# Row maxima of the softmax stage taken in 18 of a group's 20 steps, ten of 48 two groups ahead

## The diff under test

The maxima of a group are in 48 pieces. Ten of them are now taken in steps 16 to 19 of the group two ahead of theirs (2 or 3 a step), the other 38 in steps 0 to 13 of the group before theirs (2 or 3 a step). For the second group, which has no group two ahead, 39 pieces go into the first 11 steps. The first piece of a group in step 16 still waits until the split of the maxima before it has read its PSUM bank (m_step), which happens in step 15. The number of products and of reductions and their shapes stay as they were.

```diff
-        M_END = 14
-
-        def maxes_after(u):
-            return range(NM * min(u, M_END) // M_END, NM * min(u + 1, M_END) // M_END)
+        M_END, M_NEXT, M_STEPS = 14, 16, 20
+        M_EARLY = NM * (M_STEPS - M_NEXT) // (M_STEPS - M_NEXT + M_END)
+
+        def spread(first, after, steps, s):
+            return range(first + (after - first) * s // steps, first + (after - first) * (s + 1) // steps)
+
+        M_LATER = [spread(M_EARLY, NM, M_END, s) for s in range(M_END)]
+
+        def maxes_after(it, s, tail):
+
+
+            if s >= M_NEXT:
+                return 2, spread(0, M_EARLY, M_STEPS - M_NEXT, s - M_NEXT)
+            if s >= M_END:
+                return 1, range(0)
+            if isinstance(it, int) and it == 0 and s < tail:
+                return 1, spread(0, M_LATER[tail - 1].stop, tail, s)
+            return 1, M_LATER[s]
...
+                def wanted(it, ahead):
+                    return not (isinstance(it, int) and it + ahead >= NG)
+
                 def last(it):
-                    return isinstance(it, int) and it == NG - 1
+                    return not wanted(it, 1)
...
                             pe_scores(2 * (s % 2), s, stacks[:, i], KR + 3).then_inc(sb_ps, 1)
-                            if not last(it):
-                                if s == 0:
-                                    pe.wait_ge(stack_in[1][(i + 1) % 3], 1 + 16 * 12 * (rnd + (i + 1) // 3 + 1))
-                                maxes(it + 1, (i + 1) % 3, maxes_after(s))
+                            ahead, some = maxes_after(it, s, TAIL)
+                            if wanted(it, ahead):
+                                if s == M_NEXT or s == 0 and isinstance(it, int) and it == 0:
+                                    pe.wait_ge(stack_in[1][(i + ahead) % 3], 1 + 16 * 12 * (rnd + (i + ahead) // 3 + 1))
+                                maxes(it + ahead, (i + ahead) % 3, some)
...
-                        if s < NU and not last(it):
-                            maxes(it + 1, maxes_after(s))
-                            if s == M_END:
+                        if s < NU:
+                            ahead, some = maxes_after(it, s, TAIL)
+                            if wanted(it, ahead):
+                                maxes(it + ahead, some)
+                            if s == M_END and not last(it):
                                 join(it + 1)
-                            if s == M_END + 1:
+                            if s == M_END + 1 and not last(it):
                                 parts(it + 1)
```

More of the change, by code:

```diff
@@ L1212, in lm_tower @@
         NM = len(MAXES)
-        assert NM % 3 == 0 and NU % 2 == 0
-        M_END = 14
-        def maxes_after(u):
-            return range(NM * min(u, M_END) // M_END, NM * min(u + 1, M_END) // M_END)
+        assert NM % 3 == 0 and NU % 2 == 0 and NU == 20
+        M_END, M_NEXT, M_STEPS = 14, 16, 20
[11 more added lines that the diff above has]
+            return 1, M_LATER[s]
         am_ps, am_done, am_all, mT_ps, m_step, m_out = (
```

## The computation

```python
q = q.reshape(B, S, H, Dh).transpose(0, 2, 1, 3)   # k and v alike; B=2, S=1024, H=16, Dh=16
score = jnp.einsum('bhnd,bhmd->bhnm', q, k) * scale
causal = jnp.tril(jnp.ones((S, S), dtype=bool))
score = jnp.where(causal, score, -jnp.inf)
attn = jax.nn.softmax(score, axis=-1)
out = jnp.einsum('bhnm,bhmd->bhnd', attn, v)
```

## Baseline

| | |
|---|---|
| median of 3 runs | 1266.4 us (1262.88 to 1273.22) |
| profiled execution, its own time | 1266.37 us |
| its span in the profile | 1264.6 us |
| busy over the span: PE / DVE / ACT | 989.1 / 822.9 / 649.8 us |
| L1343 DVE reductions of the maxima | x384, 548 ns each, 186.1 us busy |
| L1277 PE products of the maxima | x384, 353 ns each, 112.9 us busy |
| L1326 ACT exponentials | x160, 937 ns each, 147.4 us busy |
| first to last reduction of maxima | 815.4 to 1099.8 us |

### Profiler output for the unedited kernel

The page is one execution under the profiler, slowest core; times in us unless marked ns, Lnnn a source line. Parts: engine busy times, 40 slices in busy tenths (PEclk is TensorE's granted clock), DMA queues, the critical chain, the costliest instruction groups (busy, mean ns, idle before and its releaser), DMA issues. The chain is left out here.

```text
span 1264.6 us, 17955 instructions
## 1 busy us (share of the span) xinstructions
PE 989.1 (78%) x5745; PEld 526.9 (42%) x5745; DVE 822.9 (65%) x1513; ACT 649.8 (51%) x868; POOL 492.7 (39%) x403
## 2 busy tenths in 40 slices
PE   4867576777677777767999908779888988887999
PEld 4756112222222221553555506533343343336788
DVE  5372699999999999464455465377676666707422
ACT  1533588888888888222222204215544555563642
POOL 5246877787777777103555414620000000001200
PEclk9978667776776676867999959859999999999999
DMA  7027730330330000061222143852133330000001
GB/s 262 30 70 180 98 52 2 51 51 1 50 50 0 0 1 1 15 254 49 73 72 73 53 141 110 170 72 32 23 49 53 52 47 7 2 1 2 9 26 34
DMA packets 46746, 73.12 MB, mean 58 GB/s; under 512 B 8208, under 2 KB 28944, under 8 KB 46416
## 3 DMA queue, kind: packets, MB, share of 16 engines
q1 hardware_dynamic: 41648, 57.71, 22.1%
q0 software_dynamic: 5024, 14.42, 3.7%
HBM read 49.99 MB, written 21.89 MB: 57 GB/s over the span
## 5 line engine op out<-in xcount | busy, mean ns | idle before, releaser
L520 PE MATMUL ps<-stacks 96*128 96x512 bf16 (+7 forms) x768 | 240.0, 387 | 114.6 <-DVE soft_probs L692 96.6
L707 POOL TENSOR_TENSOR soft_probs<-soft_probs 128x1024 f32<-128x1024 f32 (+2 forms) x160 | 274.5, 1722 | 91.9 <-DVE soft_probs L692 91.8
L1343 DVE TENSOR_REDUCE mx<-ps 128x1 f32<-128x512 f32 (+3 forms) x384 | 186.1, 548 | 69.6 <-PE ps L1280 56.1
L1326 ACT ACTIVATE probs<-ps 128x1024 f32<-128x1024 f32 (+2 forms) x160 | 147.4, 937 | 152.6 <-PE ps L524 88.6
L520 PEld LDWEIGHTS ps<-stacks 96*128 96x128 bf16 (+1 forms) x768 | 74.5, 107 | 291.9 <-DVE soft_probs L692 188.3
L682 DVE TENSOR_SCALAR soft<-ps 128x1024 f32<-128x1024 f32 (+2 forms) x160 | 177.0, 1107 | 20.0 <-PE ps L524 16.2
L692 DVE TENSOR_TENSOR soft_probs<-ps,soft 128x1024 f32<-128x1024 f32 (+2 forms) x160 | 177.8, 1111 | 17.1 <-ACT soft L671 16.9
L669 ACT ACTIVATE soft<-soft 128x1024 f32<-128x1024 f32 (+2 forms) x160 | 154.7, 967 | 51.6 <-DVE soft L682 48.7
L671 ACT ACTIVATE soft<-soft 128x1024 f32<-128x1024 f32 (+2 forms) x160 | 155.4, 972 | 5.1
L1277 PE MATMUL ps<-stacks 96*128 96x512 bf16 (+3 forms) x384 | 112.9, 353 | 21.0 <-DVE mx L1343 18.1
L544 PE MATMUL ps<-soft_probs,vg 128*32 128x512 f32 (+3 forms) x768 | 120.3, 711 | 9.8 <-POOL soft_probs L707 5.1
(11 more groups left out here) (199 smaller groups left out, 1469.2 us busy)
## 6 DMA issues: line engine op xcount, KB each, us to landing
stacks<-qk_parts SPq DMA_DIRECT2D x192, 128.0 KB, 5.9
qk_parts<-splits SPq DMA_DIRECT2D x32, 384.0 KB, 2.5
ew<-in_expert_w SPq DMA_DIRECT2D x8, 768.0 KB, 8.5
ffn_xT<-y_rows SPq DMA_DIRECT2D x16, 256.0 KB, 4.6
raw_w<-in_w SPq DMA_DIRECT2D x2, 1024.0 KB, 7.4
x_rows<-ffn_xn SPq DMA_DIRECT2D x2, 1024.0 KB, 5.6
out<-h SPq DMA_DIRECT2D x16, 128.0 KB, 1.7
wqkv_sb<-in_wqkv SPq DMA_DIRECT2D x2, 768.0 KB, 13.9
```

The costliest lines, as they stand in the source:

```text
L520: last = nc.tensor.matmul(ps[:, first_bank + bank, col:col + cols], stack[0:rows_, 1, j, i * P:(i + 1) * P], stack[0:rows_, 0, j, q0:q0 + ...
L707: nc.gpsimd.tensor_tensor(pr, pr, pr, ALU.mult).then_inc(sq_done, 1)
L1326: nc.scalar.activation(filled(probs[:, s % NP], s), filled(ps[:, 2 * (s % 2):2 * (s % 2) + 2, :], s), ACT.Exp).then_inc(p_done, 1)
L1343: nc.vector.reduce_max(dst, ps[:, MAX_BANKS[w % 3], 0:keys], AX.X).then_inc(am_done, 1)
```

## On the chip

The kernel now needs 0.96% less time.

| | before | after |
|---|---|---|
| median of 7 runs each | 1267.33 us (1260.71 to 1273.22) | 1255.77 us (1253.91 to 1258.83) |
| ratio, with its 95% interval | | 0.9904 (0.9879 to 0.993) |
| span of the profiled execution | 1264.6 us | 1253.4 us |
| a group of the softmax stage | 37.43 us | 35.33 us |

What follows compares the result with a forecast made beforehand. The prediction took TensorE to set the pace in the softmax stage. Six tenths of some 25 us of waits saved, less 2.5 us for a new wait, gave 12.5 us saved and 1254 us, range 1243 to 1265 us.

Steps and rivals of the forecast that it cites:

- TensorE sets the pace and the moved products cost what they save: Softmax stage: TensorE busy 26.24 of 29.80 us with maxima, 7.13 of 7.70 without; moving ten products saves no TensorE work.
- A true loss of 3.7 us a group in waits for reductions: TensorE waiting for a reduction to free one of three banks: about 20 us from 870 to 1075 us, some 25 in all.
- Six tenths of it go: 15 us over seven groups: Over the seven groups that take maxima, six tenths of some 25 us lost to waits for reductions is saved: 15 us.
- VectorE's load falls by a fifth: Early steps, with 2 or 3 maxima instead of 3 or 4: VectorE's load falls from 24.16 to about 20 us.
- the part about the ring of three banks: Early steps: with 2 or 3 maxima a step, the ring of three banks covers most bursts; no separate size given.
- A new wait of 0.3 to 0.5 us a group: Step 16: the first product waits for the second operation of the split, some 2.5 us over six groups.
- The strongest way to the other side: Early waits lose only 5 us; 24 late steps expose exponentials by 7 us, besides 2.5: about 1271 us, no separate chance.
- The sum: Whole kernel: 25 x 0.6 - 2.5 = 12.5 us saved, near 1254 us.

## Review

### Why the prediction was right, and where its terms were off

- **Main cause.** The softmax stage is eight groups of 20 steps. The 48 products a group that feed the row maxima go through three PSUM banks, and the kernel before had 3 or 4 of them in each of 14 steps. At the fourth product of a step TensorE, which takes its instructions in order, stands before a bank that VectorE hasn't reduced yet, with all scores and values behind it: six such waits make 3.7 of the 6.2 us that its weight loads wait for reductions in a group. The change makes it 2 or 3 products in each of 18 steps, so that no step has a fourth; the waits at all other products stay (2.5 us before, 2.7 after). That takes the weight load's waits for reductions from 6.2 to 2.7 us in a group and a group from 37.43 to 35.33 us; six groups gain so. That the number in a step is the cause, more than the moving of ten products or VectorE's load, is shown by two runs: with the ten moved and the other 38 as crowded as before, a group took 36.83 us, 0.60 of the 2.10 us (after a new wait of 0.4 us that comes with the moving); with the same 38 in the same 14 steps but as 4 and 1 or 4 and 2, it took 37.14 us, and seven waits stood at the seven fourth products (4.0 of 4.4 us).
- **TensorE sets the pace and the moved products cost what they save.** Right as to the work: 267 matmuls a group before and after, VectorE busy 26.06 and 26.04 us. TensorE stood idle for 4.13 of 37.43 us before and 2.63 of 35.32 us after. The other 0.6 us is in its busy time (33.30 and 32.69 us); matmuls overlap in the trace, and a break lays bare the end of the one before it, which would make this waiting too, but that wasn't tested. In the Trainium skill, "Perfetto Trace Analysis", section "Optimization Strategy", a gap that repeats on the engine that should be saturated is read as a hint at too few buffers. Here the gap repeats in each group and the ring of three banks is the buffer, but more than half of it (3.5 of 6.2 us) could be closed by the order of the work with the three banks as they were; more banks were not tried.
- **A true loss of 3.7 us a group in waits for reductions, taken as the weight load's 31.1 us less what a running product hides.** About right: with reductions over 128 columns only, the old order took 33.96 us a group, 3.5 us less, and still waited 1.8 us there.
- **Six tenths of it go: 15 us over seven groups.** The size held by luck: two errors cancel. Per group the gross gain is 2.10 plus the 0.39 us of the new wait, 2.5 us or two thirds; but only six groups gain: in the first one, whose first 11 steps still take 39 products, 3 or 4 a step, it was 0.25 us. 6 x 2.5 = 15 us.
- **Why six tenths: VectorE's load falls by a fifth.** This reason failed. With the same lower load but the products bunched as 4 and 1 or 4 and 2 a step, 0.29 of the 2.10 us were kept. What counts is whether a step has a fourth product for three banks; the part about the ring of three banks, that it covers most bursts, held only for bursts of up to three.
- **A new wait of 0.3 to 0.5 us a group, of the first early product until VectorE's split of the maxima has read the same bank.** Right: 0.42 us in each of six groups, and a group 0.39 us shorter once the transposed maxima were put in another bank.
- **A wait it didn't see.** The values product after step 8 (probabilities times values) now waits 0.67 us a group for VectorE's normalisation of an output, which stands behind that step's reductions. Before, a product of a maximum waited 1.05 us at about the same place for a reduction behind that same normalisation. The first three lines are of the kernel before, start and duration first:

```profile
1014.58 0.42 DVE L570 TENSOR_TENSOR v_attn<-ps,rden 128x256 f32 x1
1014.92 1.94 DVE L1343 TENSOR_REDUCE mx<-ps 128x1 f32<-128x384 f32 x4
...
1015.52 0.34 PE L1277 MATMUL ps<-stacks 96*128 96x384 bf16 x1 [1.05 <-DVE mx L1343]
```

  and these of the changed kernel:

```profile
1006.41 0.42 DVE L570 TENSOR_TENSOR v_attn<-ps,rden 128x256 f32 x1
...
1007.07 1.06 PE L544 MATMUL ps<-probs,vg 128*32 128x512 f32 x8 [0.67 <-DVE v_attn L570]
```

  So a part of the old wait changed its name. No run isolated it.
- **The strongest way to the other side** (a fifth of the loss goes, and the late steps expose the exponentials by 7 us) didn't come about: in the stretch from the exponential of step 14 to that of step 2 of the next group, which holds the late steps, nine added products made 1.96 us, or 0.17 us each without the wait for the split; the same nine taken out of the rest gave 4.07 us, 0.45 us each.
- **The sum.** Forecast 12.5 us, measured 11.6 us by medians. In the profiled executions 12.6 us are from six groups and 0.25 us from the first stretch. The other 2.4 us of the stage come with the granted clock in one group, and 4.0 us were lost outside the stage, where nothing was changed; both are differences between single executions.

### What to carry to other kernels

Where an in-order engine feeds another one through a ring of buffers, count how many such products stand in a row in each step, and whether they are more than the buffers, before counting the consumer's load (only a ring of three was tried here): at the same load in the same stretch, 4 and 1 instead of 3 and 2 a step gave back 1.81 of 2.10 us a group. Look for steps where the consumer is idle (here 1.90 of 7.70 us busy), even two iterations ahead, but use them to thin the rest evenly; moving alone brought 0.60 us a group. And compare weight-load waits by the time of a repeated group, not by their sum: 3.5 us fewer of them (6.2 to 2.7) gave 2.1 us.

### What the runs showed of the hardware

A reduction out of PSUM has a large fixed part. By shape, in the kernel before, two groups of it:

```profile
L1343 DVE TENSOR_REDUCE mx<-ps 128x1 f32<-128x512 f32 x48 | 31.6, 682 | 3.1 <-PE ps L1277 3.1
...
L1343 DVE TENSOR_REDUCE mx<-ps 128x1 f32<-128x128 f32 x16 | 4.5, 284 | 10.9 <-PE ps L1280 10.9
```

From 128 to 512 columns it grows by 398 ns, 1.04 ns a column; taken back to no columns, 151 ns are left. So cutting all of them to 128 columns brought a wide one from 682 to about 288 ns, not to a quarter, and halved the mean of all (548 to 288 ns). In the Trainium skill, "VectorE: DVE Perf Modes", section "The perf-mode tier table (the rule you actually need)", this operation has only the slowest mode, 1x, which the same page's "Side-by-side: where the cycles go for N=2048 bf16" puts at one element a cycle. With the 0.96 GHz of its "Specifications" that makes an estimate of 1.04 ns a column, and the trace agrees (1.04 ns).

In the profiled executions the third group of the stage was longer than its neighbours in every kernel. Each has one gap of 1.8 to 3.4 us there on TensorE, which the profile puts down to issue. In all eight profiles it lies between steps 10 and 11, just where the kernel's loop over three groups at a time turns back for its second round; where that loop is left, three groups later, there is no such gap (the sixth window took 37.35 us before and 35.24 us after). Where the mean granted clock of the group stayed 1.00, it was 2.2 to 2.8 us longer (changed kernel 37.60 against 35.33 us); where it was 0.91 to 0.95, 3.5 to 6.3 us (before: 42.07 against 37.43 us, at 0.92). Before, the clock was lower behind that gap of 2.2 us, 0.73 and 0.71 in the windows from 977 to 989 us; after, it stayed at 1.00 behind one of 2.1 us. The length of the gap doesn't decide it: with a gap of 2.7 us the clock stayed 1.00 (the kernel with the normalisation moved), with one of 1.8 us it was 0.95 (the changed kernel with short reductions). That the loop makes the gap is an inference from its place, as no run unrolled it; why the clock follows the gap only in some executions stays open.
